# Where the window loop transposes the previous window's output and the FFN weights

## The diff under test

Two calls that transpose the first and the second half of the previous window's `y1_bf`, and the weight preparation, are now emitted together behind the projection, the residual and the store of the current window. The order of the remaining instructions relative to each other is kept; no buffer or size changes. With `which=2` the flush emits the first half too if it has not been emitted.

```diff
@@ before the transposes of a_bd (have_w2)
-                    flush_typf(which=1)
-
                     @blk.tensor
                     def _(t_, gw=gw, wpar=wpar):
                         b.wait(t_, "T", bd_done[gw])
@@ after the attention-output matmuls
                     o_mm_done[gw] = b.tok("T")
-
-                    flush_typf(which=2)
-                    prep_trs(2)
 
                     oevac_done[gw] = ("A", abase[0] + 8)
@@ after the loop over k2 (xr load, projection, residual, y1_f32 store)
                             b.inc(g.dma_start(y1f_h.ap()[s, 128 * rt:128 * (rt + 1), :],
                                               y1_f32[:, rsl, :]), "pk%d" % rsl, 16)
                         pk_done[grt] = b.tok("pk%d" % rsl)
+
+                    flush_typf(which=2)
+                    prep_trs(2)
 
                     pending_typf[0] = (gw, s, n)
```

## The computation

```python
# x (16, 4096, 1024) f32; 16 heads of 64; windows of 256 rows, step 128
qkv = x @ W_qkv + b_qkv
for each window and head:                 # attention over channels, 64 x 64
    A = softmax(q_w^T k_w * 64 ** -0.5)   # sums over the 256 rows
    o = A v_w^T                           # (64, 256)
x = layernorm(x + concat(o)[:4096] @ W_out + b_out)
gate, up = x @ (w_gate/127).T, x @ (w_up/127).T      # hidden 3072, int32 weights
x = layernorm(x + (silu(gate) * up) @ (w_down/127).T)
```

## The kernel as it stood

| what | value |
|---|---|
| time, 2 runs | 3386.83 and 3599.25 us, median 3493.04 |
| profiled execution: time, span | 3384.11 us, 3382.6 us |
| PE busy | 2909.0 us (86%) |
| ACT busy | 1248.5 us (37%) |
| DVE busy | 935.4 us (28%) |
| POOL busy | 183.0 us (5%) |
| PE busy, first 15 of 40 slices | mostly 7 tenths |
| PE busy, slices of the second stage | 9 tenths |
| mean granted PE clock, share of full | 0.961 |

### Its profile

One profiled execution on the slowest core, in us unless ns is written; L12 is line 12 of the kernel. 1 busy time (PEld: TensorE's weight loads), 2 busy tenths in 40 slices (PEclk: granted clock), 3 DMA queues, 4 the chain that ended last, 5 costly groups with the idle time before them and its releaser, 6 DMA issues.

```text
span 3382.6 us, 61096 instructions; the slowest of 8 cores (3366.8 to 3382.6 us)
## 1 busy us (share of the span) xinstructions
PE 2909.0 (86%) x23368; PEld 1971.0 (58%) x23368; DVE 935.4 (28%) x1750; ACT 1248.5 (37%) x2721; POOL 183.0 (5%) x324
## 2 busy tenths in 40 slices
PE   0777777777766663999999999999999999999997
PEld 0343434334433332777777777777777777777775
DVE  0444444344434431112212212222212212212221
ACT  0254444534443443233433423423323333323333
POOL 1011111101111100000000000000000000000000
PEclk9998989899988896999999999999999999999998
DMA  7233434333443343411111111111101101101100
GB/s 124 57 100 119 119 100 121 102 94 102 126 131 110 106 149 135 144 45 51 38 39 51 39 38 51 40 37 51 45 32 51 45 32 51 45 33 50 45 32 26
DMA packets 77214, 245.68 MB, mean 73 GB/s; under 512 B 8576, under 2 KB 8576, under 8 KB 76928
## 3 DMA queue, kind: packets, MB, share of 16 engines
q0 software_dynamic: 43744, 138.96, 14.5%
q1 hardware_dynamic: 33184, 102.81, 9.2%
HBM read 175.16 MB, written 102.76 MB: 82 GB/s over the span
## 4 chain that ended last, share of the span: by engine, by line
PE 59%; ACT 0%; DMA 0%; DVE 0%; issue 0%; SPq 0%; POOL 0%; ACTq 0%; DVEq 0%; POOLq 0%
PE psum_qkv L1041 20%; PE psum_O L1022 10%; PE psum_S L1051 10%; PE psum_TR L1051 10%; PE psum_O L1026 10%; DMA wuT<-wuT_scr 0%; DVE y2pre L1096 0%; ACT y L1206 0%; ACT y2sq L1189 0%; ACT y2sq L1186 0%; SPq L986 0%; ACT L1186 0%; DVE h_bf L1072 0%; SPq L978 0%; ACT l2vpe L1199 0%
## 5 line engine op out<-in xcount | busy, mean ns | idle before, releaser
L1041 PE MATMUL psum_qkv<-y1fm_sb,wgT 128*128 128x256 bf16 x6144 | 797.9, 273 | 19.6 <-DMA y1fm_sb<-y1fm_scr 19.6
L1041 PEld LDWEIGHTS psum_qkv<-y1fm_sb,wgT 128*128 128x128 bf16 x6144 | 601.7, 98 | 247.1 <-issue 19.9
L1136 ACT ACTIVATE sg_bf<-psum_qkv 128x256 bf16<-128x256 f32 x768 | 293.6, 382 | 1186.8 <-PE psum_S L1051 672.3
L1022 PE MATMUL psum_O<-wdT,h_bf 128*128 128x512 bf16 x1536 | 581.9, 379 | 0.6 <-DVE h_bf L1072 0.6
L1026 PE MATMUL psum_O<-wdT,h_bf 128*128 128x512 bf16 x1536 | 582.0, 379 | 0.0
L1051 PE MATMUL psum_S<-y1fm_sb,wuT 128*128 128x256 bf16 x3072 | 398.9, 273 | 5.4 <-DMA wuT<-wuT_scr 5.4
L1051 PE MATMUL psum_TR<-y1fm_sb,wuT 128*128 128x256 bf16 x3072 | 398.1, 273 | 0.0
L1072 DVE TENSOR_TENSOR h_bf<-psum_TR,sg_bf 128x256 bf16<-128x256 f32 x384 | 163.2, 425 | 794.4 <-PE psum_O L1022 675.2
L1072 DVE TENSOR_TENSOR h_bf<-psum_S,sg_bf 128x256 bf16<-128x256 f32 x384 | 163.1, 425 | 758.3 <-PE psum_O L1022 717.3
L522 PE MATMUL psum_qkv<-wqkv_bf,x_fm 128*128 128x512 bf16 x816 | 314.3, 385 | 60.2 <-DVE q_tm L550 55.0
L1051 PEld LDWEIGHTS psum_S<-y1fm_sb,wuT 128*128 128x128 bf16 x3072 | 300.8, 98 | 40.9 <-issue 5.8
(11 more groups left out here) (141 smaller groups left out, 2337.9 us busy)
## 6 DMA issues: line engine op xcount, KB each, us to landing
xr<-x SPq DMA_DIRECT2D x64, 512.0 KB, 3.4
y1dbg<-y_f POOLq DMA_DIRECT2D x64, 512.0 KB, 3.1
y1r<-y1dbg SPq DMA_DIRECT2D x64, 512.0 KB, 4.2
out<-y POOLq DMA_DIRECT2D x64, 512.0 KB, 2.9
y1fm_scr<-y1fm_stage POOLq DMA_DIRECT2D x8, 2048.0 KB, 7.6
y1fm_sb<-y1fm_scr SPq DMA_DIRECT2D x32, 512.0 KB, 3.2
xt_bf<-x POOLq DMA_DIRECT2D x34, 256.0 KB, 7.7
wqkv_bf<-wqkv POOLq DMA_DIRECT2D x8, 768.0 KB, 28.4
```

The lines of the kernel that those rows point to most:

```text
L1022: b.inc(t_.matmul(down_ps[:, 1024 * rs:1024 * rs + 512], lhsT, wdT[:, hc, 0:512], start=(hc == 0), stop=(hc == 23), skip_group_check=True) ...
L1041: b.inc(t_.matmul(gate_ps[hsl], wgT[:, hc, 128 * dc:128 * (dc + 1)], y1fm_sb[:, gsl, dc, :], start=(dc == 0), stop=(dc == 7)), "T", 1)
L1136: b.inc(a.activation(sg_bf[:, hsl, :], gate_ps[hsl], AF.Silu), "A", 1)
```

## Forecast, written ahead of the run

No engine was taken as full: the attention stage's path alternates between TensorE, VectorE and ScalarE once a window. Terms of 252 and 68 us gave +320 us on the profiled 3384 us; 3700 us was expected, range 3590 to 3830.

## On the chip

Slower: a run takes 14.3% more time than it did.

| kernel | median, us | against before |
|---|---|---|
| before | 3386.74 | 1 |
| changed | 3870.18 | 1.1429 (95% interval 1.1416 to 1.1442) |

The changed kernel is slower by 14.3%, 483 us, where 3700 us was forecast with 3830 us as the upper end. The direction was right and the size was not.

A forecast was written before the change was run, and what follows sets the result against it.

The forecast's parts named there:

- the strongest way to a faster kernel: Window loop: store wait hidden, only the earlier projection counts, 3.6 us in 28 windows, 3280 us; faster by over 2%: 0.04.
- the term of 10.5 us in 24 windows, 252 us: Windows outside w_down: weight store queued behind y1_f32 stores delays VectorE's second copy; q_tm near 552.8 against 542.22.
- the earlier projection: Attention stage: projection starts behind the second of eight attn_out evictions, some 3.6 us before the transposes end.
- The w_down term: Four w_down windows, six copies following one another: second copy slips, q_tm from 1082.5 to about 1100, +17 us each, 68 us.

## Afterwards

### Why the direction was right and the size wrong

Names used here: q_tm is VectorE's first piece of q of the next block, and a window is the time from one q_tm to the next; at_bf is VectorE's copy of the transposed attention matrix, with which the window's output starts; y1pre is the projection plus the residual, one for each half; psum_qkv is the PSUM buffer of the q pass, which also takes transposes.

**The main cause: a store that waits in a queue.** The change put the stores of the transposed weights behind the layernorm's y1_f32 stores in GpSimd's program order, and VectorE cannot fill the only wT_stage buffer again before its store has landed. In a window of the changed kernel the first copy ended at 1087.83 us, its store was issued at 1096.07, right behind the y1_f32 store of 1095.54, and the next copy could start only at 1099.26. With the y1_f32 stores alone emitted last again the kernel took 3598 us instead of 3870; with two buffers alone 3545 us; with both 3512.7 us. Two buffers in the kernel before the change gave 3358.6 us. The forecast named this mechanism, and it held. Of the 483 us some 330 are the exposed wait with what follows from it ((3870 - 3513) - (3387 - 3359) = 329), and some 154 are left with both repairs (3513 - 3359). Of these 154, by core 4 of the two kernels, 127 lie where no copy waits for a store in either (from the first q_tm to the end of the 24 windows, 1010.3 against 883.4 us), and 30 in the four windows of w_down (193.9 against 164.2), where a copy still waits up to 6.2 us for one.

This behaviour is also in the Trainium skill, PSUM — Partial Sum Buffer, section Engine vs sequencer instructions, which calls the queues of ScalarE, VectorE and GpSimd strict first-in, first-out. The trace agrees: the weight store was ready 8.2 us before it left.

**The claim that this wait could be hidden behind the next q pass** was the strongest way to a faster kernel (3280 us). It fell: VectorE's queue has q_tm behind the waiting copy, and in the second sequence the q pass waits for that copy as well, because it frees psum_qkv. TensorE stood idle for 11.16 us there.

**The step that failed is the term of 10.5 us in 24 windows, 252 us.** The windows cost 401 us. Taken apart on a plain window of the first sequence (q_tm at 675.74 and 726.23 us, at_bf at 690.87), which costs 16.4 us more than a plain one before:
- 10.6 us is the forecast itself.
- 2.2 us is the base. The window it was worked out on took 36.6 us, while most take 34.2 us; from at_bf to q_tm it needed 22.99 us against 20.76. Reading the starts of q_tm over the whole stage first would have shown that.
- 1.8 us is the chain from at_bf to q_tm, 35.36 us against the 33.57 forecast. Most of it, 1.4 us, lies in the projection: the first y1pre starts 12.63 us behind at_bf, not 11.27. Some 0.9 us of this is a later start: the projection's second matmul stands 5.93 us behind at_bf (696.80 us), where the forecast puts it at 5.02. The forecast let the projection begin behind the second of ScalarE's eight evictions of attn_out, but by the program its second matmul waits for the fourth; and its text moves the projection by 3.6 us, its sum by 4.0. The other 0.5 us is about two more matmuls at 0.43 us than in the window of the forecast.
- 1.8 us is the k pass, whose q_tm to at_bf part takes 15.13 us instead of 13.37, with most matmuls 0.43 us apart behind an idle stretch.

In a plain window of the second sequence, which costs 17.0 us more, the k pass costs nothing, but the chain from at_bf to q_tm takes 4.8 us more than forecast (38.34). 3.3 us of that is VectorE's wait for the q pass, which could not begin before the copy and ran at a granted clock of 0.60. Every fourth window pays about 5 us more, as the 2 MB store of y1fm_stage right ahead of the weight store, which was hidden before, now counts. The stretch at the change of sequences, with two windows and their four jobs, costs 20 us in all.

**The slower clock was left out altogether.** In seven windows the mean granted clock fell from 0.95 to 0.77. In the idle stretch it was 0.50, the level of 1.2 GHz, and in a dense stretch of the same window 1.00 (2.4 GHz). With the same matmuls, PE was busy for 201.92 us in the seven windows instead of 182.19. The trace has 512-column matmuls 0.43 us apart at the low level and 0.215 us at the high one. The Trainium skill, TensorE: Matmul & The Clock Gate, section "Wait — 56ns, not 53.3ns?", gives 426.7 ns from start to start for 512 columns at the low level and about 215.7 at the high one, and the trace agrees. In the second sequence the slower matmuls also take back a part of the earlier projection: it starts 2.0 us sooner (its second matmul 5.91 us behind at_bf instead of 7.92), where 3.6 us was forecast, and its first half takes 1.0 us longer (5.41 us to the last of its matmuls, instead of 4.40). The first y1pre gains 2.0 us all the same, because no copy stands ahead of it any more.

**The w_down term was right**: 17 us in four windows, 68 us, against 73 measured (187.67 to 260.80; one by one 17.2, 15.8, 23.2 and 17.0). The fourth has only one job, three copies instead of the six of the forecast, so that it fits there too is partly luck.

**The moved work** was only priced where it delayed q_tm behind the store, and it has a price of its own: with both repairs and no store wait a window takes 41.0 us instead of 34.1. The first y1pre comes 2.0 us sooner behind at_bf, but q_tm comes 12.4 us behind the second y1pre instead of 3.9, because copies, scalings and transposes now stand between them. That price was measured with both groups of transposes moved. Moving those of y1_bf alone cost nothing (1.0003), so the weight preparation seems to carry it, but moving that alone was run only with the store wait in it (430 us), so this is not shown. Whether the 154 us are mostly the round trips between VectorE and TensorE, the psum_qkv block or the slower clock was not separated either.

### What to carry to other kernels

When a block of code is moved, look at every engine's queue that it issues to, not only at the busy one: a store of 0.55 us placed behind another that waits for a layernorm held VectorE for 11 us and TensorE behind it. A single-buffered stage whose wait is hidden today (a second buffer was worth 25 us) is a debt that a reordering calls in (325 us). And work out the sum on a typical window, after listing the lengths of all, and count the matmuls that will run at the low clock.

### What was not expected of the hardware

The q pass behind an idle stretch of 11 us starts with matmuls 0.43 us apart instead of 0.215, for 4.3 us from 1100.48 us on. But the long stretch is not what costs this: with both repairs TensorE waited only 2.32, 1.35 and 1.39 us around two blocks of eight transposes, and the q pass behind them still had its first nine matmuls 0.43 us apart, from 885.44 to 888.85 us. So a chain of short round trips between VectorE and TensorE had nearly the same price in clock. And a 2 MB store issued ahead of a 256 KB one lengthened the time from the smaller one's issue to the copy that waits for it from 3.2 to 7.6 us.
